# Two conv layers, per group of eight images, as a third thread of the transformer loop

### What does this kernel compute?

```
x: (128, 512, 6, 6) float32
def conv_layer(x):                       # twice: L0, L1; 32 heads of 16 channels, 3x3 cells of 2x2 pixels
    g = (x - mean) / sqrt(var + 1e-5)    # over the 16 channels x 36 pixels of one head
    means, maxs = mean and max of g over 16 channels and each 2x2 cell
    se(f)  = relu(sum_h f*f1_w + f1_b) * f2_w + f2_b
    gate   = sigmoid(upsample_3_to_6(se(means)*v_w[0] + se(maxs)*v_w[1] + v_b))
    return x + g*gate + g
x = conv_layer(conv_layer(x))
t = tokens(x)                            # (128 images, 36 tokens, 512)
t = t + attention_16_heads(LN(t))        # causal-like mask, Wq Wk Wv Wo
t = t + quantised_linear(LN(t))          # ternary weight, 8-bit activations
t = t + attention_32_heads_8_groups(LN(t))
t = t + gelu_steps(LN(t) @ W1.T) @ W2.T  # 512 -> 2048 -> 512
```

### What does the change do?

- The prologue is gone. A conv thread `conv(i, place)` of 37 steps takes one group of 8 images (2 rows per partition) through both layers. Group 0 runs in a new first part (`EARLY`) with five steps of the weight thread. Groups 1 and 2 and the rest of the weight thread run beside stage A of group 0, in the order `FIRST`. In the loop, group i+3 runs beside stage A of i+1 and stage B of i, in the order `WITH_CONV`. The loop has 13 turns in place of 14; the turn after it (`late`) and the last one run without the conv thread.
- The order of A against B in the loop is a new list, written by hand, in place of the one computed from `SPANS_A` and `SPANS_B`.
- Within a conv group the sums and maxima go over the 16 channels first (36 numbers left per head), then over the cells. Layer two takes its sums and maxima from those of layer one, multiplied by the gate, and does not read the rows again.
- The rest of a weight tile is one VectorE instruction in place of a ScalarE copy and a GpSimd subtraction. The weight tiles' stages lie in `region_b` and in `lo_w2`. The descale factors are computed with each tile.
- The loop reads `conv_out` of a group after its write in the turn before; the rows of the conv thread lie where the first attention keeps its probabilities, so it starts after that attention and the next one waits for its write.

```diff
-CT = 8
-CSTEPS = B * CHEADS // (CT * P)
+CT = GS * CHEADS // P
...
-                    for j in range(len(tiles) + 2):
-                        if j % 4 == 0 and j // 4 < TICKS:
-                            roots(j // 4)
...
-                            pool.tensor_tensor(block_of(lo, j - 2), staged(j - 2), block_of(hi, j - 2),
-                                               ALU.subtract).then_inc(w_lo, 1)
...
-                            A(block_of(hi, j - 2), staged(j - 2), ACT.Copy, scale=scale).then_inc(w_hi, 1)
-                            act.wait_ge(w_hi, splits(j - 1))
-                            A(staged(j - 2), staged(j - 2), ACT.Copy, scale=scale).then_inc(w_fit, 1)
...
+        early = [Place(qt_b[:, :], tail_b, early_junk), Place(sb_.rows[:, 0:XE], tail_b, early_junk)]
+        steady = Place(after_a[:, 0:XE], after_a[:, 4 * KC * P:], after_a[:, XE:XE + ROW])
...
-        SPANS_A = [2, 3 * KC - 2, 3, 4, GS + 3 - 7 + KC, 7, 0, 2, 3, 2, 1]
-        SPANS_B = [KC + 2, GS + 3, KC + 1, 5, 8, FC - 8, 4, 2, 3, 4 * KC - 9, 1]
...
+        EARLY_WEIGHTS = 5
+        EARLY = list(
+            'CCCCCCWCCCCCCWCCCCCCWCCCCCCWCCCCCWCCCCCCCC')
+        FIRST = list(
+            'ACAWWCCAWWCCAWCACWCAWCCCAWCCAACWCACCWCCCACACWWACWAWWACWCCAWC'
+            'ACWACCACACCACCCADCDADDDDADDADDADDDADDDDADDAADDAADAADADDADDAD'
+            'DADDDDDADDDAAA')
+        WITH_CONV = list(
+            'BBBABBBABBAABABABBABABABABABABBABBABABBABABABABABABABABABABB'
+            'BBACABCACBCACBCAAACCBCCACBABCCBCBCBBABCCCACBCCACBCACBCCABCCB'
+            'CBCBACBCCBCBCABCACB')
+        BOTH = [x for x in WITH_CONV if x != "C"]
...
-            begin("rows", 0)
+            begin("early", 0)
+            w = weights()
+            c = conv(0, early[0])
+            for which in EARLY:
+                next(w if which == "W" else c)
+            begin("rows", 0)
             for _ in rows_in(0, None):
                 pass
             begin("first", 0)
-            for _ in stage_a(0, True):
-                pass
-            with eng.Fori(0, NG - 2) as i:
+            run(FIRST, A=stage_a(0, True), W=w, C=conv(1, early[1]), D=conv(2, early[0]))
+            begin("loop", 0)
+            with eng.Fori(0, NG - 3) as i:
                 begin("both", i)
-                together(stage_a(i + 1, True), stage_b(i))
+                run(WITH_CONV, A=stage_a(i + 1, True), B=stage_b(i), C=conv((i, 3), steady))
+            begin("late", NG - 3)
+            run(BOTH, A=stage_a(NG - 2, True), B=stage_b(NG - 3))
...
             @block.sync
+                with sp.Fori(0, NG - 3) as i:
                     sp.wait_ge(bk_ok[2].sem, bk_ok[2].n(i + 1, GS))
+                    sp.wait_ge(cout.sem, cout.n((i, 2), 16))
                     load(i + 2)
+                    sp.wait_ge(pv_mm[2].sem, pv_mm[2].n(i + 1, GS))
+                    conv_in((i, 3), steady)
+                    conv_out((i, 3), steady)
                     store(i)
...
+                def conv(i, place):                                    # VectorE
...
+                    for half, op in ((sums, ALU.add), (peaks, ALU.max)):
+                        ch.mark(v.tensor_reduce(half.rearrange("p (t s) -> p t s", t=CT),
+                                                place.x.rearrange("p t (c s) -> p t s c", c=CH), AX.X, op))
+                        yield
+                    for l in range(2):
...
+                        if l:
+                            ch.mark(v.tensor_tensor(x4, x4, g4, ALU.mult))
...
+                        for r in range(CT):
+                            v.scalar_tensor_tensor(x, x, nm[:, CT + r:CT + r + 1], rep(gate[:, :, r], 1, [P, CH, S]),
+                                                   ALU.add, ALU.mult).then_inc(applied.sem, 1)
...
+                def weights():                                         # VectorE
+                    for u in range(WEIGHT_STEPS):
+                        if tile_at(u - 1) is not None:
+                            tile_scale(tile_at(u - 1))
+                        j = tile_at(u - 2)
+                        if j is not None and tiles[j][0] != "tern":
+                            dve.wait_ge(w_hi, splits(j + 1))
+                            v.scalar_tensor_tensor(block_of(lo, j), staged(j), wsc[tiles[j]][:, 1:2], block_of(hi, j),
+                                                   ALU.mult, ALU.subtract).then_inc(w_lo, 1)
+                        yield
```

More of the change, by code:

```diff
@@ L628, in build, with __init__, take_ @@
         hq = sb("h_steps", [P, FB, T], I16)
+        class Place:
+            def __init__(self, rows, small, junk):
+                self.x = rows.rearrange("p (t n) -> p t n", t=CT)
+                self.junk = junk
+                at_ = [0]
+                def take_(n):
+                    at_[0] += n
+                    return small[:, at_[0] - n:at_[0]]
+                self.sm = take_(2 * CT * S)
+                self.gate = take_(CT * S)
+                self.rr = take_(18 * CT)
+                self.quart = take_(18 * CT)
+                self.thr = take_(18 * CT)
+                self.fus = take_(CELLS * CT)
+                self.cells = take_(2 * CELLS * CT)
+                self.sum = take_(CT)
+                self.nm = [take_(2 * CT) for _ in range(2)]
+                self.sq = [take_(CT) for _ in range(2)]
+                self.var = take_(CT)
+                self.root = [take_(2 * CT) for _ in range(2)]
+                self.shift = take_(CT)
+                self.used = at_[0]
@@ new lines, in build, with parts_shape @@
+        slots = [region[:, 0:SLOT], region[:, SLOT:2 * SLOT], spare[:, 0:SLOT], spare[:, SLOT:2 * SLOT]]
+        whole = tiles.index(("w2", 0)) // SLOTS * SLOTS
+        slot_of = [j % SLOTS if j < whole else (j - whole) % 2 for j in range(len(tiles))]
+        wsum = tokens_ab[:, 0:len(tiles)]
+        wall = tokens_ab[:, len(tiles):2 * len(tiles)]
+        wsc = {w: tokens_ab[:, 40 + 2 * k:42 + 2 * k] for k, w in enumerate(tiles)}
+        bias_sq = tokens_ab[:, 80:81]
+        def parts_shape(n):
+            if n == "tern":
+                return KC, C
+            kc, cols = shapes[n]
+            return kc, min(cols, SLOT // kc)
@@ L629, in build, with staged, block_of, splits @@
+        def staged(j):
+            kc, cols = parts_shape(tiles[j][0])
+            return slots[slot_of[j]][:, 0:kc * cols].rearrange("p (c n) -> p c n", c=kc)
+        def block_of(parts, j):
+            n, o = tiles[j]
+            if n == "tern":
+                return tern[:, :, :]
+            cols = parts_shape(n)[1]
+            return parts[n][:, :, o * cols:(o + 1) * cols]
+        def splits(j):
+            return sum(n != "tern" for n, _o in tiles[:j])
         planes = scratch[:, :].rearrange("(b h) (c s) -> b (h c) s", b=B, c=CH)
@@ L638, in build @@
         pad_ok = sem("pad_ok")
+        small_in = sem("small_in")
+        pool_const = sem("pool_const")
+        const_ok = sem("prologue_const")
+        landed = [sem(f"w_landed{k}") for k in range(SLOTS)]
+        w_sum = sem("w_sum_ok")
+        w_all = sem("w_all")
+        w_bias = sem("w_bias")
+        w_scale = sem("w_scale")
+        w_hi = sem("w_hi")
+        w_lo = sem("w_lo")
+        wchain = sem("w_chain")
+        cx_in = sig("conv_x_in", 16)
+        cchain = sig("conv_chain", 23)
+        nm_ok, feats_ok, mixed, mix_read, up_ok, gate_ok, cvar_ok, cells_ok = (
+            sig(f"conv_{n}", 2) for n in ("mean_ok", "feats_ok", "mixed", "mix_read", "up_ok", "gate_ok", "var_ok",
+                                          "cells_ok"))
+        root_ok = sig("conv_roots_ok", 4)
+        csq_ok = sig("conv_square_ok", 2 * CT)
+        applied = sig("conv_applied", 2 * CT)
+        shift_ok = sig("conv_shift_ok")
+        cres_ok = sig("conv_res_ok", CT)
+        cout = sig("conv_out", 16)
         xt_in = sig("xt_in", 16 * KC)
@@ L678, in build, with tile_at, run, conv_name @@
         W2_ORDER = [(o + e, k) for o in range(0, KC, 2) for k in range(4) for e in range(2)]
[L683 to L698 removed]
+        CONV_STEPS = 37
+        SUM_AT = []
+        for j in range(len(tiles)):
+            earlier = [k for k in range(j) if slot_of[k] == slot_of[j]]
+            SUM_AT.append(max([j] + [x + 1 for x in SUM_AT[-1:]] + [SUM_AT[k] + 4 for k in earlier[-1:] if j > whole + 1]))
+        WEIGHT_STEPS = SUM_AT[-1] + 3
+        def tile_at(u):
+            return SUM_AT.index(u) if u in SUM_AT else None
+        EARLY_WEIGHTS = 5
[10 more added lines that the diff above has]
+        BOTH = [x for x in WITH_CONV if x != "C"]
+        STEPS_A = BOTH.count("A")
+        def run(order, **threads):
+            for which in order:
+                next(threads[which])
+            for which in set(order):
+                assert next(threads[which], None) is None, which
+        def conv_name(i):
+            return i if isinstance(i, int) else "loop"
         def steps(k):
@@ L940, in stage_b @@
                     yield
```

(146 more changed lines are left out.)

622 lines of the change are left out of this document (242 added, 380 removed).

### What did one profiled run look like?

The page is one execution under the profiler, slowest core; times in us unless marked ns, Lnnn a source line. Parts: engine busy times, 40 slices in busy tenths (PEclk is TensorE's granted clock), DMA queues, the critical chain, the costliest instruction groups (busy, mean ns, idle before and its releaser), DMA issues.

```text
span 2857.2 us, 53276 instructions
## 1 busy us (share of the span) xinstructions
PE 2247.1 (79%) x19920; PEld 1727.6 (60%) x19920; DVE 1814.0 (63%) x4031; ACT 1472.5 (52%) x3339; POOL 734.3 (26%) x875
## 2 busy tenths in 40 slices
PE   0000066999989899899998989999999989989887
PEld 0000044776767676767676767767676767677756
DVE  7886534757576665757565656575756667575754
ACT  4554433545555464646464545455555545564644
POOL 2323320222232222213131322222323222231312
PEclk9999997999999999999999999999999999999989
DMA  4211110000000000000000000000000000000000
GB/s 173 94 60 70 62 50 1 10 10 10 10 8 3 10 10 10 10 10 10 10 10 10 10 10 10 10 10 10 10 10 3 8 10 10 10 10 9 1 9 9
DMA packets 82752, 57.77 MB, mean 20 GB/s; under 512 B 67504, under 2 KB 67504, under 8 KB 80560
## 3 DMA queue, kind: packets, MB, share of 16 engines
q1 hardware_dynamic: 82480, 54.02, 6.7%
HBM read 35.14 MB, written 18.87 MB: 19 GB/s over the span
## 4 chain that ended last, share of the span: by engine, by line
PE 34%; issue 30%; POOL 11%; DVE 7%; ACT 4%; POOLq 0%; DMA 0%; DVEq 0%; SPq 0%; ACTq 0%
PE banks L763 22%; POOL region_b L1064 7%; PE banks L812 3%; POOL work_a L1002 3%; PE banks L858 2%; PE banks L843 2%; PE banks L833 2%; PE banks L806 1%; POOL ln_rstd_a L990 1%; ACT work_a L1085 1%; ACT kvT_a L1085 1%; DVE row_max_b L1328 1%; DVE xT_lo_b L1287 1%; DVE region_b L1339 1%; DVE xT_lo_a L1287 1%
## 5 line engine op out<-in xcount | busy, mean ns | idle before, releaser
L763 PE MATMUL banks<-region_b,hi_w 128*128 128x288 f16 x2048 | 380.2, 286 | 0.0
L1064 POOL TENSOR_TENSOR region_b<-qT_b,region_b 128x288 f16<-128x288 f32 x256 | 217.3, 854 | 523.7 <-ACT region_b L1225 523.7
L763 PE MATMUL banks<-xT_hi_b,hi_w 128*128 128x288 f16 x1024 | 294.1, 287 | 1.9 <-DVE xT_lo_b L1287 1.0
L763 PE MATMUL banks<-xT_lo_b,hi_w 128*128 128x288 f16 x1024 | 293.8, 287 | 0.0
L763 PE MATMUL banks<-xT_hi_b,lo_w 128*128 128x288 f16 x1024 | 293.7, 287 | 0.0
L763 PE MATMUL banks<-region_b,lo_w 128*128 128x288 f16 x1024 | 293.3, 286 | 0.0
L1328 DVE TENSOR_REDUCE row_max_b<-banks 72x16 f32<-72x576 f32 x128 | 96.0, 750 | 266.6 <-PE banks L812 266.5
L763 PEld LDWEIGHTS banks<-region_b,hi_w 128*128 128x128 f16 x2048 | 200.4, 98 | 48.9
L1206 ACT ACTIVATE h_steps<-banks,descale 128x288 int16<-128x288 f32 x256 | 127.2, 497 | 123.0 <-PE banks L763 123.0
L370 PE MATMUL mix_psum<-lo_w,mix 128*128 128x144 f32 x8 | 3.4, 527 | 229.2 <-DVE lo_w L452 229.2
L1002 POOL TENSOR_TENSOR region_b<-region_b,block 128x288 f32<-128x288 f32 x128 | 85.1, 670 | 382.0 <-ACT region_b L1184 362.0
(11 more groups left out here) (305 smaller groups left out, 6794.0 us busy)
## 6 DMA issues: line engine op xcount, KB each, us to landing
conv_rows<-in_x SPq DMA_DIRECT2D x4, 2304.0 KB, 15.1
conv_out<-conv_rows SPq DMA_DIRECT2D x4, 2304.0 KB, 10.0
kvT_a<-conv_out SPq DMA_DIRECT2D x64, 144.0 KB, 3.5
out_tokens<-region_b SPq DMA_DIRECT2D x16, 576.0 KB, 3.7
stage<-in_w SPq DMA_DIRECT2D x7, 1024.0 KB, 4.9
stage<-in_q SPq DMA_DIRECT2D x2, 1024.0 KB, 7.2
stage<-in_k SPq DMA_DIRECT2D x1, 1024.0 KB, 11.8
stage<-in_v SPq DMA_DIRECT2D x1, 1024.0 KB, 13.8
```

Source lines behind the costliest of these rows:

```text
L763: r = mm(dst, wp[:, c, cols], xp[:, c, :], start=(c == 0 and k == 0), stop=(c == chunks - 1 and k == 2))
L1064: pool.tensor_tensor(al[:, g, :], hs[:, g % FB, :], ah[:, g, :], ALU.subtract).then_inc(al_ok.sem, 1)
```

### What were the times without the change?

| what | value |
|---|---|
| time, median of 3 | 2854.6 us |
| time of the profiled execution, its span | 2858.93 us, 2857.2 us |
| busy TensorE, VectorE, ScalarE, GpSimd | 2247.1, 1814.0, 1472.5, 734.3 us |
| mean granted TensorE clock | 0.955 of full |
| first read-back of `conv_out` for stage A ends | 366.89 + 3.76 us |
| DMA traffic | 57.77 MB |

### What happened to the run time?

New time over old: 0.9532, so faster.

The changed kernel takes 2723.91 us (median of four runs, 2723.5 to 2725.17) where the kernel before took 2856.61 us beside it: a ratio of 0.9532, 95% interval 0.951 to 0.9553, so about 133 us less. The profiled execution took 2723.5 us, its span is 2721.7 us, and the mean granted clock of TensorE is 0.92 of full in place of 0.955.

The account below looks back on a forecast made before the run. Before the change VectorE paced the 366 us prologue, then TensorE the 151 us turns. Start 226 us less, conv in the loop 65 more, new order 15 less: net 176 less, 2680 us, range 2600 to 2770.

Parts of the forecast that it names:

- The main cause of the gain: Start of the kernel: the 366 us prologue goes, leaving one group's conv on the path; 250 us for 476, 226 less.
- The conv of the first group: Before stage A: loading, constants, two conv layers, weight steps and the trip through DRAM take about 75 us.
- The stage beside the rest of the weights: First stage A with twelve weight tiles and two conv groups beside it: 175 us in place of 110.
- Load slots and in-order lists: First stage A: no engine is full, but four load slots, later two, and in-order lists make chains, 175 us for 110.
- The conv thread's cost in the loop: 13 loop turns each carry a conv group, about 18 us VectorE and 6 ScalarE: 5 us a turn, 65 us added.
- a chain that delays evictions: Loop turns: VectorE fits at 115 of 151 us, but the conv's chain delays evictions in between, 5 us a turn.
- The new order of the two stages: Loop: the new order of A and B may win about 1 us in each of 15 turns, 15 us less.
- The way to a slower kernel: Loop: 18 us VectorE plus 4 us waits fall whole on 13 turns, 286 against 226, about 2910 us; chance of slower 0.04.

### Why the prediction held, and which of its steps missed

The forecast was 2680 us in a range of 2600 to 2770; measured were 2723.9 us. The direction and the range held, the sum was 44 us too low. In the spans 135.5 us were won of the 176 forecast; 33.6 of the missing 40.5 us lie at the start, 6.9 behind it.

**The main cause of the gain held.** The kernel is 133 us faster because the conv layers of all 128 images no longer run ahead of the transformer: only one group of eight is on the path, so the first read-back of the conv result starts at 64.92 us in place of 366.89. Of the 135.5 us in the spans, 192.4 are won before the loop, 59.8 given back in its first 14 turns, 2.9 won after them. No run removes the prologue and nothing else: the new way to the rest of a weight tile and the new order of the stages came with it and were not put back alone.

**The conv of the first group** was put at 75 us with its trip through DRAM. It took 68.7 (64.92 + 3.81). Near, but partly by luck: its terms left out about 15 us of the stalls below, and others were too large (a gated update took 0.8 us, not 1.3 to 1.6).

**The stage beside the rest of the weights**, the first group's stage A with twelve weight tiles and two conv groups beside it, was put at 175 us, so that the loop would begin at 250. It took 215 us, the loop began at 283.8, and the start won 192.4 us where I had 226. This is the step that missed. The busy times were not the fault: I had 128 us for VectorE and 98 for ScalarE, and from 81 us on 113.4 and 84.6 came. Nor was the low granted clock of that stretch, 0.63: its matmuls were busy for 71.6 us where the kernel before had 66.8 in the same stage. Load slots and in-order lists were named as the limit. Not counted were GpSimd's changes between the sum over partitions and ordinary instructions, 5.8 to 7.8 us each, although the trace of before already showed 67.8 us of idle time without a releaser ahead of its 17 sums. In a prologue with 261 us of VectorE work they did not stand out; now they stand between the attention's mask products, which stage A waits for, and the conv's roots. With the partition sums left out altogether the loop began at 230.1 us, 53.6 us earlier, at the same busy times, and the kernel took 2673.7 us in place of 2723.9. With the sum done as a matmul it took 2680.9 us. So without these stalls the start comes out 20 us better than my 250, and its other terms were too large.

**The conv thread's cost in the loop** was put at 5 us a turn, 65 us. With the conv work of the loop left out the kernel took 2662.4 us, so it costs 61.6 us, 4.7 a turn. The size held, partly by luck, as it was an estimate beside 18 us of VectorE per turn, and 13.1 came. The reason given, a chain that delays evictions, is half shown: in the profiled turns TensorE idles only 1.5 us more, and its matmuls take 2.5 us more, 0.9 of that two new matmuls and the rest a granted clock of 0.94 in place of 0.96. The visible 5.8 us wait at the conv's mixing matmul was not the cost: without conv work it was gone and the waits of a turn still came to 13.2 us against 13.7; moved three blocks later it shrank to 1.4 us, other waits grew, and the kernel became 22 us slower. The place in the turn matters. 3.9 us more of VectorE in the middle of the conv, by reading the rows twice, made a turn 3.8 us longer (2778.6 us in all); this lengthened the conv's chain as well, so load and chain are not separated. 3.6 us less at its beginning left a turn 0.9 us shorter (2714.8 us), where an edit outside the loop, the sum as a matmul, had made it 0.8 us shorter. Which instructions of the thread carry the 4.7 us is open.

**The new order of the two stages** was put at 1 us won in each of 15 turns. With the conv work out, a turn took 151.9 us in the profiled execution, against 151.2 before: nothing in the loop. The one turn without conv work and outside the loop took 149.9 us, and the last stretch is 2.9 us shorter: about 4 us in all. So most of the 15 us did not come.

**The way to a slower kernel** needed the conv's VectorE time, put at 18 us, and 4 us of waits to fall whole on each of 13 turns. VectorE's part was 13.1 us, and 4.7 us in all fell on a turn.

Taking the second layer's sums and maxima from those of the first, scaled by the gate, is a part of the change worth 54.6 us by itself: with the rows read again in the second layer the kernel took 2778.6 us in place of 2723.9. In the profiled executions, 58.9 us apart, 45 lie in twelve turns of the loop and 13 ahead of them.

### What carries over to other kernels?

Moving a serial prologue beside the main loop wins the prologue less what the moved threads wait for; sum their stalls, not only their busy time, and look first at idle time for which the profile names nothing that ended it. Do not alternate between GpSimd's partition sum and ordinary instructions on a path (5.8 to 7.8 us at each change): put the sums together, or do them elsewhere, and count what an in-order engine there then waits for its input (as matmuls they won 43 us, with 39 us of new waits on TensorE). A wait that the profile names is not the cost of what stands there when work behind it was waiting too; the price of an extra thread is measured by leaving it out, and depends on the place in the turn. A difference of 0.8 us in a turn of 155 says nothing here: it came without an edit to the loop, with a granted clock of 0.95 in place of 0.94.

### What did the runs show of the hardware?

- GpSimd stands still 5.8 to 7.8 us at each change between the partition sum and an ordinary instruction, in both directions, and the gap belongs to no instruction in the trace; the sum itself takes 0.4 us. With the sums left out no such gap was left.
- TensorE's granted clock stands in the rows as a mean between its two levels, 2.4 GHz (1.00) and 1.2 GHz (0.50). It was 0.63 in the stretch from 81 to 284 us, where the matmuls were busy for 72 of 202 us; but in the first 366 us of the kernel before, with 6.78 us of matmuls, the row has 1.00. So a low busy share alone does not tell it. In one turn of the loop, the two stretches around the 5.8 us wait at the mixing matmul had 0.80 and 0.86 (first view), against 1.00 in the matching stretches of the run without conv work (second view). In the last 30 and 26 us of that turn it is the other way round, 1.00 against 0.93. That this wait lowers the clock is not shown: with it cut to 1.4 us the clock of the loop was 0.94 as well.

```profile
1011.00:1021.00 10.00, 4.22 (x30) 3.03 (x28) 7.13 (x25) 7.78 (x19) 3.50 (x6) 0.80 0.00 0
1021.00:1031.00 10.00, 10.00 (x74) 7.62 (x72) 9.72 (x33) 4.94 (x13) 5.13 (x4) 0.86 0.01 2
```

```profile
994.00:1004.00 10.00, 10.00 (x84) 7.99 (x82) 8.76 (x24) 7.33 (x17) 3.16 (x4) 1.00 0.01 2
1004.00:1014.00 10.00, 5.87 (x51) 4.44 (x49) 8.59 (x21) 5.18 (x14) 4.13 (x5) 1.00 0.00 1
```
